# A Mamba and mixture-of-experts layer: routing with fewer VectorE operations, norm statistics on ScalarE, units at new steps

## What was changed

Norm statistics: instead of batch-norm instructions on VectorE, ScalarE makes one pass that accumulates -x/256 and a second that accumulates (x - mean)^2; GpSimd divides by 256 where it makes the scales. Routing: the top 8 are taken from the exponentials themselves and the weights are exp / (sum of the top 8); VectorE keeps max, match_replace, the sum over the top 8 and two reciprocals. ScalarE adds 1 to the gate's exponential, makes the mask (Relu of minus the replaced values, which are -1) and the scaled weights, now exp of all 64 experts times 1/s8, not only of the chosen ones. `ON_POOL` goes from 15 to 11 steps of 32, and most units have another step. Not shown below: a scratch tile, smaller tiles, the row numbers made ahead of the expert phase, and where the first two sequences' statistics are issued.

```diff
@@ -275,7 +275,7 @@
                 sp.dma_start(to_c, rows_c.broadcast_to([P, BCN * L])).then_inc(c_in[c], 16)
 
             def store_rows(q):
-                sp.wait_ge(route, ROUTES * q + ROUTES)
+                sp.wait_ge(weights_ready, q + 1)
                 sp.dma_start(at(table_v, q), rows[:, :, :]).then_inc(rows_stored, 16)
 
             def store_counts(q, h):
...
@@ -387,11 +385,11 @@
 
             def scales_x(k):
                 wait_apart(pool, ln0, 3 * k + 2)
-                pool.tensor_scalar(rstd[:, 0, :].unsqueeze(2), mv[:, 0, :, 1:2], EPS, None, ALU.add)\
+                pool.tensor_scalar(rstd[:, 0, :].unsqueeze(2), mv[:, 0, :, 1:2], 1.0 / DM, EPS, ALU.mult, ALU.add)\
                     .then_inc(scales0_ready, 1)
-                pool.tensor_scalar(rstd[:, 1, :].unsqueeze(2), mv[:, 0, :, 1:2], 1.0 + EPS, EPS * EPS,
+                pool.tensor_scalar(rstd[:, 1, :].unsqueeze(2), mv[:, 0, :, 1:2], (1.0 + EPS) / DM, EPS * EPS,
                                    ALU.mult, ALU.add).then_inc(scales0_ready, 1)
-                pool.tensor_scalar(keep[:, :].unsqueeze(2), mv[:, 0, :, 0:1], -1.0, None, ALU.mult)\
+                pool.tensor_scalar(keep[:, :].unsqueeze(2), mv[:, 0, :, 0:1], 1.0, None, ALU.mult)\
                     .then_inc(scales0_ready, 1)
                 pool.wait_ge(scales0_ready, 6 * k + 2)
                 pool.tensor_tensor(rstd[:, 0:2, :], rstd[:, 0:2, :],
@@ -406,15 +404,13 @@
 
             def scales_x1(k):
                 wait_apart(pool, ln2, 3 * k + 2)
-                pool.tensor_scalar(rstd[:, 2, :].unsqueeze(2), mv[:, 1, :, 1:2], EPS, None, ALU.add)\
+                pool.tensor_scalar(rstd[:, 2, :].unsqueeze(2), mv[:, 1, :, 1:2], 1.0 / DM, EPS, ALU.mult, ALU.add)\
                     .then_inc(scales2_ready, 1)
-                wait_apart(pool, scales2_ready, 4 * k + 1)
-                pool.tensor_scalar(shift[:, 2, :].unsqueeze(2), mv[:, 1, :, 0:1], -1.0, None, ALU.mult)\
-                    .then_inc(scales2_ready, 1)
+                wait_apart(pool, scales2_ready, 3 * k + 1)
                 pool.tensor_tensor(rstd[:, 2, :], rstd[:, 2, :], minus_half[:, 0:NT], ALU.pow)\
                     .then_inc(scales2_ready, 1)
-                pool.wait_ge(scales2_ready, 4 * k + 3)
-                pool.tensor_tensor(shift[:, 2, :], shift[:, 2, :], rstd[:, 2, :], ALU.mult)\
+                pool.wait_ge(scales2_ready, 3 * k + 2)
+                pool.tensor_tensor(shift[:, 2, :].unsqueeze(2), mv[:, 1, :, 0:1], rstd[:, 2, :].unsqueeze(2), ALU.mult)\
                     .then_inc(scales2_ready, 1)
 
             def halves(t, hf):
@@ -452,17 +448,20 @@
                         read_state(b, h, s)
 
             scales_x(0)
-            scales_x(1)
             step_sizes(0, 0)
             step_inputs(0, 0)
             for n in range(LEAD):
                 scan_input(0, 0, 0, n)
+            scales_x(1)
             turns(pool, turn)
             scales_x1(B - 1)
 
             pool.wait_ge(prep_full, B * PREP_USES)
             pool.wait_ge(bc_stored, 16 * B)
             pool.memset(xd[:, 0:DM], 0.0).then_inc(consts, 1)
+            pool.wait_ge(decay_ready, B * NS)
+            pool.iota(row_of, pattern=[[TILES, E]], base=0, channel_multiplier=0,
+                      allow_small_or_imprecise_dtypes=True).then_inc(consts, 1)
 
             def gather_tile(e, r):
                 wait_apart(pool, tile_ready, e + 1)
...
@@ -533,6 +532,27 @@
                     i = act.activation(state_of(n)[:, k, :], dt[:, j, :], ACT.Exp, scale=neg_a[:, j, n:n + 1])
                 i.then_inc(decay_ready, 1)
 
+            def moments(s, which, k, src, scrap):
+                for i in range(NT):
+                    m = act.activation(scrap[:, i, :], src[:, i, :], ACT.Identity, scale=-1.0 / DM,
+                                       accum_out=mv[:, which, i, 0:1])
+                m.then_inc(s, 1)
+                act.wait_ge(s, 3 * k + 1)
+                for i in range(NT):
+                    m = act.activation(scrap[:, i, :], src[:, i, :], ACT.Square, bias=mv[:, which, i, 0:1],
+                                       accum_out=mv[:, which, i, 1:2])
+                m.then_inc(s, 1)
+
+            def moments_x(p):
+                act.wait_ge(x_loaded, 16 * p + 16)
+                wait(act, scales0_ready, 6 * p)
+                moments(ln0, 0, p, xin, scrap)
+
+            def moments_x1(q):
+                act.wait_ge(post_read, q * POST_USES + POST_MT[1] + 1)
+                wait(act, rows_stored, 16 * q)
+                moments(ln2, 1, q, x1, rows[:, :, 0:DM])
+
             def norm_x(p):
                 act.wait_ge(scales0_ready, 6 * p + 6)
                 wait(act, prep_full, (p - 1) * PREP_USES + PREP_T[1] + 1)
@@ -550,7 +570,7 @@
                 m.then_inc(xs_ready, 1)
 
             def norm_x1(q):
-                act.wait_ge(scales2_ready, 4 * q + 4)
+                act.wait_ge(scales2_ready, 3 * q + 3)
                 wait(act, rows_stored, 16 * q)
                 for i in range(NT):
                     m = act.activation(rows[:, i, 0:DM], x1[:, i, :], ACT.Identity, bias=shift[:, 2, i:i + 1],
@@ -642,11 +662,20 @@
                 act.copy(x2T[:, f, :], pobank).then_inc(post_read, 1)
 
             def router_exp(q):
-                act.wait_ge(route, q * ROUTES + 2)
-                for i in range(NT):
-                    act.activation(pr[:, i, :], lg[:, i, 0:E], ACT.Exp, bias=negmax[:, i:i + 1],
-                                   accum_out=esum[:, i:i + 1])
+                act.wait_ge(route, q * ROUTES + 1)
+                for i in range(NT):
+                    act.activation(pr[:, i, :], lg[:, i, 0:E], ACT.Exp, bias=negmax[:, i:i + 1])
                 act.activation(eg.unsqueeze(2), lg[:, :, E:E + 1], ACT.Exp, scale=-1.0).then_inc(exp_ready, 1)
+                act.wait_ge(exp_ready, 2 * q + 1)
+                act.activation(gate_s, eg, ACT.Identity, bias=1.0).then_inc(exp_ready, 1)
+
+            def weights(q):
+                act.wait_ge(route, q * ROUTES + 3)
+                act.activation(maskb[:, :, :], rep[:, :, :], ACT.Relu, scale=-1.0).then_inc(mask_ready, 1)
+                act.wait_ge(route, q * ROUTES + ROUTES)
+                for i in range(NT):
+                    m = act.activation(rows[:, i, DM:ROW], pr[:, i, :], ACT.Identity, scale=s8[:, i:i + 1])
+                m.then_inc(weights_ready, 1)
 
             def read_counts(q, h):
                 act.wait_ge(post_full, q * POST_USES + POST_C + 1)
...
@@ -719,6 +748,8 @@
                         read_g(q, f)
                 if s == G_AT[1] + AFTER_G:
                     glu_gate(q)
+                if s == MOMENTS2:
+                    moments_x1(q)
                 if s == NORM2:
                     norm_x1(q)
                 for f in range(FM):
@@ -731,6 +762,8 @@
                     hid_silu(q)
                 if s == ROUTER_EXP:
                     router_exp(q)
+                if s == WEIGHTS:
...
@@ -744,10 +777,14 @@
                         post_at(b - 1, 1 - h, s)
                     if prep:
                         prep_at(b + 1, 1 - h, s)
-
+                    if s == MOMENTS0 and not (isinstance(b, int) and b + 2 >= B):
+                        moments_x(b + 2)
+
+            moments_x(0)
             act.wait_ge(made, MADE)
             for s in range(NS):
                 prep_at(0, 0, s)
+            moments_x(1)
             for n in range(2):
                 decays(0, 0, 0, n)
             turns(act, turn)
...
@@ -895,7 +932,7 @@
                 m.then_inc(post_full, 1)
 
             def count(q):
-                pe.wait_ge(route, q * ROUTES + MASK_STEP)
+                pe.wait_ge(mask_ready, q + 1)
                 use_post(q, POST_C)
                 for i in range(NT):
                     at = (NT - 1 - i) * P
...
@@ -1031,20 +1068,6 @@
             dve.wait_ge(made, 2)
             dve.tensor_scalar(neg_a[:, :, :], neg_a[:, :, :], -1.0, -LEAST, ALU.mult, ALU.min).then_inc(made, 1)
 
-            def moments(s, which, k, src):
-                for i in range(NT):
-                    m = dve.bn_stats(stats[:, which, i, :], src[:, i, :])
-                m.then_inc(s, 1)
-                wait_apart(dve, s, 3 * k + 1)
-                for i in range(NT):
-                    m = dve.bn_aggr(mv[:, which, i, :], stats[:, which, i, :])
-                m.then_inc(s, 1)
-
-            def moments_x(p):
-                dve.wait_ge(x_loaded, 16 * p + 16)
-                wait(dve, scales0_ready, 6 * p)
-                moments(ln0, 0, p, xin)
-
             def conv(p, j):
                 dve.wait_ge(conv_begun, p * J + j + 1)
                 for k in range(PAD):
@@ -1075,44 +1098,26 @@
                 dve.tensor_tensor(x1[:, 2 * c:2 * c + 2, :], po_tok, xs[h][:, 2 * c:2 * c + 2, :], ALU.add)\
                     .then_inc(post_read, 1)
 
-            def moments_x1(q):
```

(125 more changed lines are left out.)

## What the kernel has to compute

```python
xn = (x - mu) * rsqrt(var + 1e-5) * ln_g + ln_b
xp, z = split(xn @ in_proj_w.T)               # 512 channels each
xc = silu(conv4(xp) + conv_b)                 # causal, depthwise
dt, Bm, Cm = split(xc @ x_proj_w.T)           # 16, 16, 16
dt = softplus(dt @ dt_proj_w.T + dt_proj_b)
h_t = exp(dt_t * A) * h_(t-1) + (dt_t * xc_t) * Bm_t      # 16 states a channel
y = (sum_n h * Cm + xc * D) * silu(z)
m = gelu(y @ out_proj_w.T) @ glu_w.T + glu_b
x = x + m_a * sigmoid(m_b) + skip             # block is fed layernorm(x)
n2 = layernorm(x)
shared = (silu(g) * u) @ shared_down_w * sigmoid(n2 @ shared_gate_w)
probs = softmax(n2 @ gate_w); w, idx = top_k(probs, 8); w = w / sum(w)
pos = rank of the token among those of its expert; only pos < 128 are served
x = x + sum_k w_k * expert_idx_k(n2) + shared
```

## Baseline

| | before |
|---|---|
| median of three runs | 4976.88 us |
| the profiled execution, its span | 4968.66 us, 4966.9 us |
| VectorE busy | 4132.1 us, 83% |
| GpSimd busy | 4167.7 us, 84% |
| TensorE busy | 3806.3 us, 77% |
| ScalarE busy | 3220.0 us, 65% |
| routing instructions of VectorE that the diff deletes (L1101, L1102, L1104, L1112 to L1115) | 4.9 + 227.6 + 24.1 + 12.6 + 21.0 + 13.6 + 13.6 = 317.4 us |
| norm statistics of VectorE (L1036 twice, L1040) | 44.6 + 44.2 + 24.3 = 113.1 us |

### Profiler output for the unedited kernel

The page is one execution under the profiler, slowest core; times in us unless marked ns, Lnnn a source line. Parts: engine busy times, 40 slices in busy tenths (PEclk is TensorE's granted clock), DMA queues, the critical chain, the costliest instruction groups (busy, mean ns, idle before and its releaser), DMA issues.

```text
span 4966.9 us, 56503 instructions
## 1 busy us (share of the span) xinstructions
PE 3806.3 (77%) x16000; PEld 2357.7 (47%) x16000; DVE 4132.1 (83%) x4214; ACT 3220.0 (65%) x4799; POOL 4167.7 (84%) x2223
## 2 busy tenths in 40 slices
PE   4677888877877878887877878887877878876465
PEld 2444445544444445454544445554444445543343
DVE  3888998888889999888888998888888998885433
ACT  4666777766667777676767777776667777763111
POOL 4988899888888899888888899888888898883476
PEclk7788888888888888888888888898888888888767
DMA  2122112222222112222222112222222102220566
GB/s 108 73 84 74 57 48 77 84 84 80 84 84 77 55 41 83 84 84 80 84 84 82 55 37 81 84 84 80 84 84 83 59 35 78 79 79 11 144 156 135
DMA packets 138165, 389.74 MB, mean 78 GB/s; under 512 B 14496, under 2 KB 97632, under 8 KB 104560
## 3 DMA queue, kind: packets, MB, share of 16 engines
q1 hardware_dynamic: 123504, 362.73, 20.0%
q0 software_dynamic: 14336, 23.08, 2.5%
HBM read 333.17 MB, written 52.59 MB: 78 GB/s over the span
## 4 chain that ended last, share of the span: by engine, by line
POOL 55%; issue 27%; DVE 8%; PE 5%; ACT 2%; DMA 1%; POOLq 1%; SPq 0%; DVEq 0%; ACTq 0%
POOL hs L375 31%; POOL hs L384 14%; DVE ps L1164 3%; POOL dt L425 3%; POOL dtu L429 3%; DVE hs L1164 1%; POOL rstd L397 1%; DVE stats L1036 1%; POOL hs L469 1%; PE ps L799 1%; PE ps L909 1%; DVE small L1102 1%; POOL out L492 1%; PE ps L843 1%; POOL hs L484 1%
## 5 line engine op out<-in xcount | busy, mean ns | idle before, releaser
L375 POOL TENSOR_TENSOR hs<-dtu,b_all 128x1024 f32<-128x1024 f32 x1024 | 2397.0, 2361 | 67.0 <-PE ps L799 63.1
L533 ACT ACTIVATE ps<-dt,neg_a 128x512 f32<-128x512 f32 x2048 | 1328.4, 683 | 670.3 <-DVE hs L1174 338.6
L799 PEld LDWEIGHTS ps<-ident,hs 128*128 128x128 f32 x8192 | 1058.4, 155 | 606.2 <-issue 431.3
L1164 DVE TENSOR_TENSOR_SCAN ps<-ps,hs 128x1024 f32<-128x1024 f32 x544 | 1242.8, 2285 | 88.2 <-POOL hs L375 67.6
L384 POOL TENSOR_TENSOR hs<-hs,c_all 128x1024 f32<-128x1024 f32 x480 | 1132.6, 2360 | 212.9 <-DVE hs L1164 212.9
L799 PE MATMUL ps<-ident,hs 128*128 128x128 f32 x8192 | 1190.2, 296 | 134.6 <-POOL hs L384 133.8
L1164 DVE TENSOR_TENSOR_SCAN hs<-ps,hs 128x1024 f32<-128x1024 f32 x480 | 1087.5, 2277 | 51.4 <-ACT ps L533 44.7
L909 PE MATMUL ps<-mT,w_sgu 128*128 128x512 f32 x1024 | 616.3, 734 | 311.0 <-DVE hid L1121 201.7
L1174 DVE TENSOR_TENSOR hs<-ps,c_all 128x1024 f32<-128x1024 f32 x544 | 666.0, 1224 | 35.5
L909 PEld LDWEIGHTS ps<-mT,w_sgu 128*128 128x128 f32 x1024 | 212.9, 231 | 505.9 <-DVE hid L1121 212.8
L823 PE MATMUL ps<-xnT,w_in 128*128 128x512 f32 x512 | 295.2, 706 | 124.1 <-DVE xc L1054 121.6
(11 more groups left out here) (132 smaller groups left out, 4750.7 us busy)
## 6 DMA issues: line engine op xcount, KB each, us to landing
b_all<-bc SPq DMA_DIRECT2D x128, 1024.0 KB, 8.0
c_all<-bc SPq DMA_DIRECT2D x128, 1024.0 KB, 9.7
table<-rows SPq DMA_DIRECT2D x32, 640.0 KB, 12.8
xin<-x SPq DMA_DIRECT2D x32, 512.0 KB, 3.5
out<-mT SPq DMA_DIRECT2D x32, 512.0 KB, 3.7
c_all<-egu_w SPq DMA_DIRECT2D x64, 256.0 KB, 2.9
c_all<-edown_w SPq DMA_DIRECT2D x64, 128.0 KB, 3.0
counts<-cnt SPq DMA_DIRECT2D x32, 128.0 KB, 2.4
```

The lines of the kernel that those rows point to most:

```text
L375: pool.tensor_tensor(ring(h, hf, n), dtu[:, JH * hf:JH * hf + JH, :], b_all[:, n, :].unsqueeze(1).broadcast_to([P, JH, L]), ALU.mult)\
L533: i = act.activation(state_of(n)[:, k, :], dt[:, j, :], ACT.Exp, scale=neg_a[:, j, n:n + 1])
L799: m = pe.matmul(ybank[:, i, k * P:(k + 1) * P], ring(h, hf, n)[:, k, i * P:(i + 1) * P], ident[:, :], start=False, stop=(n == N - 1), is_t ...
L1164: dve.tensor_tensor_scan(inputs if s in ON_POOL else whole, whole, inputs, 0.0, ALU.mult, ALU.add).then_inc(state_ready, 1)
```

## Timing with the edit

Run time went down by 5.9%.

The kernel after took 4678.99 us in the median (4673.31 to 4685.88, four runs); the kernel before took 4974.45 us beside it. The ratio is 0.9408, with a 95% interval of 0.9387 to 0.9428: 295 us less. The profiled execution spans 4679.2 us.

The account below looks back on a forecast made before the run. The prediction took VectorE and GpSimd together as the bound: 274 us less on the fuller of the two, some 60 us given back to ScalarE's lumps and TensorE, about 215 us less, 4760 us, range 4650 to 4890.

Parts of the forecast that it names:

- The direction: Whole kernel: the change makes it faster, chance 0.85; within 0.2% 0.03, slower 0.12.
- the same sum: Whole kernel: about 274 us less work on VectorE, some 60 us of it given back, about 215 us less, 4760 us.
- the 7.1 us are a wait behind GpSimd: VectorE's routing: the four-element addition most likely stands behind GpSimd's 2.36 us products; removing it saves 227.6 us over 32 sequences.
- VectorE's net work: VectorE: removed instructions take off 430.5 us, four more products with C per sequence add 156.7; net 274 less.
- The terms taken from VectorE's durations: VectorE: traced durations price its work, such as 128 moved products at 1.224 us and norm statistics at 44.6 a norm.
- ScalarE's added work for the statistics: Norm statistics on ScalarE: 512 activations at 0.52 us and 512 accumulator reads at 0.19, about 361 us.
- the forecast 83% of the steady part: ScalarE: busy share rises from 71% to about 83%, in two lumps of 5.6 us per sequence.
- VectorE and GpSimd together: Steady part: these two engines bind the kernel, busy 890.00 and 877.75 us in a millisecond.
- The give-back of 60 us to ScalarE and TensorE: Whole kernel: some 60 us of the 274 saved is lost to ScalarE's lumps and to TensorE, at 81%.
- the second of the two ways that I had named: Norm 2: its statistics lump lies in a chain that also holds TensorE; the first way was lumps stalling the scan.
- The new steps: Units' new places: should soften the give-back of some 60 us, not add to it; no size of their own.
- The way to the other side that I had named: Norm lumps on ScalarE: decays queue behind norm 2's chain; at 10 us per sequence, 320 in all, about 5020 us.

## Looking back

### Why the prediction held, and which of its terms did not

I forecast 4760 us with a range of 4650 to 4890; 4679 lies in it, near its low end. The direction was right; the saving was 295 us and not 215. That the time fell into the range is in part luck: I had no term for how the steps of the units and the list of steps on GpSimd fit together, and the same sum would have given 4760 us for the kernel after with its units at the old steps, which took 4971.0.

The main cause is one addition of 1 to four numbers in VectorE's routing, SBUF to SBUF, which waited behind GpSimd's products: 7.1 us in the mean, 227.6 us over 32 sequences, and 0.14 us where GpSimd was idle. With the new routing alone, nothing else of the change, the kernel took 4666.2 us against 4968.0 before; with that one addition given back to VectorE it took 4907.6. In the kernel after itself the addition was not put back.

What the wait is, the trace shows in all 31 sequences in which GpSimd is at work: the addition ended 0.02 to 0.04 us after the end of a product. In 25 of them it ended only when GpSimd had nothing more that it could start, and then GpSimd in its turn stood idle for 6.2 to 7.0 us until VectorE had made its next scan. Ahead of its products with C GpSimd idled 212.9 us before and 12.9 us with the new routing alone. The Trainium skill, page "SBUF — State Buffer", section "Who interferes with whom", says that VectorE and GpSimd share one pair of SBUF ports as an exclusive lock, and that a tensor_scalar in a two-port mode, or a VectorE operation with two inputs in SBUF, can need it. The trace agrees so far as the ends of the additions and of the products coincide; in which mode the addition ran, no run shows. The section also says that whoever issues first gets the pair and the other waits for that instruction. Here the addition was let through behind the product at work in six sequences (0.94 to 1.47 us), but in the other 25 it waited 7.87 to 13.79 us while products that came later went ahead of it; the measurement decides.

Step by step:

- That the 7.1 us are a wait behind GpSimd and go with the instruction: right.
- VectorE's net work, forecast 274 us less: 257.5 less. The terms taken from VectorE's durations held: 155.4 us for the moved products (forecast 156.7), 110.9 for the statistics (113.1), 307.5 for the routing (317.4).
- ScalarE's added work for the statistics, forecast 361 us: mis-sized. It is 3509.3 - 3283.5 = 225.8 us, read from the run with the statistics back on VectorE. A tile's two passes cost 0.40 and 0.50 us, and the 0.19 us reads of the accumulator overlap them, so a lump took 3.7 us and not 5.6. ScalarE came out at the forecast 83% of the steady part only because the turns were shorter than forecast as well: 289 us more work in place of some 381.
- "VectorE and GpSimd together" as the bound: wrong. With the new routing and all 15 products left on GpSimd, GpSimd went from 88% to 94% of the steady part and the time was 4666.2 us. Its idle 12% before were no limit: 43.4 of these 122 us in a steady millisecond were waits for VectorE's next scan, which fell to 2.2 us with the routing alone. The move of four products a sequence was therefore not a necessary part of the gain; it is 155 us that VectorE pays.
- The give-back of 60 us to ScalarE and TensorE: wrong in sign. VectorE's idle time fell, from 834.8 to 804.6 us. The move of the statistics was worth 90 us for 111 us of work. The some 20 us between are not in the scans' waits for decays (98.2 us with the statistics on VectorE, 98.5 on ScalarE) but in VectorE's wait for the matmuls of the shared expert, behind norm 2 (92.5 against 113.4 us): the second of the two ways that I had named, not the first.
- The new steps, of which I said only that they soften the give-back: mis-sized most of all. With statistics, routing and products as after but the units at their old steps, the kernel took 4971.0 us, no faster than before; the scans' waits for decays rose from 98.5 to 353.9 us. The way to the other side that I had named, statistics lumps ahead of the decays, is not what makes this loss: with the statistics on VectorE, at the same old steps and with the same products, the kernel already took 4950.9 us. What makes it is the list of 11 steps on GpSimd at the old steps of the units, for which the prediction had no term.

The kernel before, the kernel after and the six variants:

| routing | steps on GpSimd | steps of the units | statistics on | us |
|---|---|---|---|---|
| old | 15 | old | VectorE | 4968 |
| new | 15 | old | VectorE | 4666 |
| new, with the addition on VectorE | 15 | old | VectorE | 4908 |
| new | 11 | old | VectorE | 4951 |
| new | 11 | old | ScalarE | 4971 |
| new | 11 | new | VectorE | 4769 |
| new | 11 | new | ScalarE | 4679 |
| new | 15 | new | ScalarE | 4808 |

So the whole gain of 295 us can be had in two ways that end at nearly the same time: the routing alone gives 302 us, and the moved products, the statistics and the new steps, taken together, add nothing to it. The new steps are worth 292 us where 11 products are on GpSimd and the statistics on ScalarE, and the old steps want the 15.

Three things stay open. Steps laid out for the statistics on ScalarE with 15 products on GpSimd were not tried; with the steps as they are this took 4808.4 us. Which unit's step makes the decays late was not taken apart; ScalarE was itself idle for 449.4 us ahead of them at the old steps, 217.3 us of it for VectorE's products with C, and for 374.1 us at the new ones. And TensorE, with the same 16000 matmuls in every run, was busy for 3806.3 us before at a mean granted clock of 0.857 of full speed (a mean over the clock's two levels), 3700.2 us at 0.885 with the routing alone, and 3678.5 us at 0.881 after; whether a part of the gain comes by way of this clock was not tested.

### What to carry to other kernels

Look for an instruction whose mean duration is far above what its elements need: here a single addition of four numbers on VectorE, SBUF to SBUF, lasted as long as several of GpSimd's products, and taking it out was worth more than moving products between the two engines. Price such an instruction by the difference between its shortest and its mean instance in the same trace: here 7.11 - 0.14 us, 223 us over 32 sequences, and the run with the addition given back was 241 us slower. A wait inside an instruction counts as busy time, so a high busy share is no proof of a limit, and the idle time of the other engine can be the second half of the same wait. In a kernel whose engines run in fixed order, a list of steps is tuned for one distribution of the work; judge a move of work only together with new steps, and try the pieces apart, as some of them may bring nothing. Here the list of 11 with the old steps took 4950.9 us against 4666.2 for the list of 15 with them, and the list of 15 with the new steps 4808.4 against 4679.0 for the list of 11.

### What the runs showed that I had not expected

- VectorE's addition of four numbers lasted 0.14 to 13.79 us, the latter over six of GpSimd's products in a row; those products took 2.35 to 2.38 us, no longer than elsewhere (2.36 us in the mean).
- In 25 of 32 sequences GpSimd then stood idle for 6.2 to 7.0 us, waiting for the engine that it had held up.
- With the routing alone GpSimd worked 943.50 us of a steady millisecond, and VectorE's idle time was 842.7 us of the span against 834.8 before.
- The same set of operations with the same busy time of VectorE (3874.6 and 3877.6 us) took 4679 or 4971 us, by the steps of the units alone.
